# A new order of the same operations on TensorE, ScalarE, VectorE and GpSimd in a two-layer graph-attention kernel

**Profile.** How to read it: one execution, slowest core, us unless ns; L and a number is a source line. 1 busy time by engine, 2 the same in 40 slices (tenths; PEclk the granted TensorE clock), 3 DMA queues, 4 the chain that set the end, 5 groups by cost and what they waited for, 6 DMA issues and landing times.

```text
span 87.3 us, 1560 instructions; the slowest of 8 cores (85.8 to 87.7 us)
## 1 busy us (share of the span) xinstructions
PE 68.0 (78%) x512; PEld 38.8 (44%) x512; DVE 70.1 (80%) x155; ACT 54.5 (62%) x80; POOL 56.6 (65%) x73
## 2 busy tenths in 40 slices
PE   5989997569947599999869959999998949891000
PEld 5834434213310152595635736565644549580000
DVE  3706699999999999987999999999998784759500
ACT  6006099886948558467979964993799626058100
POOL 6702849999999992005999859954977622676400
PEclk9999999999999999999999999999999999999755
DMA  0998999994988649980000000000000000000440
GB/s 1 241 268 257 366 244 272 339 344 139 367 286 158 180 64 213 261 290 29 0 0 0 0 0 8 4 0 0 4 0 0 11 0 0 0 0 0 119 129 15
DMA packets 6429, 10.06 MB, mean 115 GB/s; under 512 B 400, under 2 KB 3856, under 8 KB 6416
## 3 DMA queue, kind: packets, MB, share of 16 engines
q1 hardware_dynamic: 5888, 9.65, 37.9%
q10 hardware_dynamic: 528, 0.26, 1.0%
HBM read 7.81 MB, written 2.10 MB: 113 GB/s over the span
## 4 chain that ended last, share of the span: by engine, by line
POOL 35%; DVE 16%; issue 14%; ACT 11%; POOLq 6%; PE 6%; DMA 5%; DVEq 1%
DVE TE L1318 12%; POOL ATM L1534 11%; POOL RAW L1568 8%; ACT TE L1089 6%; DMA early_in<-early 5%; POOL nrm L1606 3%; POOLq L1579 3%; POOL RES L1551 3%; POOL RS L1575 3%; POOL SPL L1556 3%; PE shared L594 2%; POOL ATM L1624 2%; POOLq L1574 2%; POOLq L1592 2%; ACT X L1098 1%
## 5 line engine op out<-in xcount | busy, mean ns | idle before, releaser
L1089 ACT ACTIVATE TE<-TE 128x1024 f32<-128x1024 f32 (+1 forms) x33 | 33.2, 1033 | 7.8 <-DVE TE L1318 6.2
L1340 DVE SCALAR_TENSOR_TENSOR TE<-ATM,early_in,scores 128x1024 f32<-128x1024 f32 (+1 forms) x17 | 19.8, 1209 | 1.1 <-PE scores L594 1.0
L1534 POOL TENSOR_TENSOR ATM<-RAW,ZB 128x512 f32<-128x512 f32 (+1 forms) x12 | 17.9, 1515 | 4.3 <-DVE ZB L1301 4.3
L1318 DVE SCALAR_TENSOR_TENSOR TE<-ATM,early_in,scores 128x512 f32<-128x512 f32 x24 | 16.3, 736 | 0.4 <-PE scores L717 0.4
L717 PE MATMUL scores<-QM,KF 32*128 32x512 f32 x64 | 9.1, 637 | 5.3 <-DVE TE L1318 5.2
L594 PE MATMUL scores<-QK 96*128 96x256 bf16 x64 | 9.4, 273 | 0.8 <-DVE TE L1340 0.6
L772 PE MATMUL outputs<-TE,V 128*32 128x256 f32 x128 | 8.2, 383 | 1.6 <-ACT OS L1082 0.9
L737 PE MATMUL outputs<-TE,V 128*32 128x512 f32 x64 | 8.5, 605 | 0.0
L594 PE MATMUL scores<-RAW,X 128*128 128x256 f32 (+1 forms) x24 | 8.2, 462 | 0.4 <-DVE X L1384 0.3
L594 PEld LDWEIGHTS scores<-QK 96*128 96x128 bf16 x64 | 5.6, 97 | 4.5 <-DVE TE L1340 2.5
L717 PEld LDWEIGHTS scores<-QM,KF 32*128 32x128 f32 x64 | 2.7, 183 | 9.2 <-DVE TE L1318 4.8
(11 more groups left out here) (147 smaller groups left out, 122.7 us busy)
## 6 DMA issues: line engine op xcount, KB each, us to landing
A<-adj SPq DMA_DIRECT2D x2, 1024.0 KB, 12.5
RAW<-adjT SPq DMA_DIRECT2D x3, 512.0 KB, 12.1
QK<-qk_parts SPq DMA_DIRECT2D x4, 384.0 KB, 6.6
fold_in<-folds SPq DMA_DIRECT2D x2, 512.0 KB, 10.3
qk_parts<-SPL SPq DMA_DIRECT2D x2, 384.0 KB, 3.2
RAW<-adjT SPq DMA_DIRECT2D x2, 256.0 KB, 5.4
qk_parts<-SPL SPq DMA_DIRECT2D x2, 256.0 KB, 3.6
early_in<-early SPq DMA_DIRECT2D x1, 388.0 KB, 4.1
```

What stands on the lines that cost most here:

```text
L1089: nc.scalar.activation(TE[s % RING][:, e * n:(e + 1) * n], TE[s % RING][:, e * n:(e + 1) * n], ACT.Exp).then_inc(exped, 1)
L1318: last = nc.vector.scalar_tensor_tensor(TE[k % RING][:, e * N:(e + 1) * N], edges, we[:, h:h + 1], scores_of(k)[:, e, :], ALU.mult, ALU.add)
L1340: nc.vector.scalar_tensor_tensor(TE[k % RING][:, e * n:(e + 1) * n], ATM[1][:, bass.ds(signs[h] + half * NT * HALF + e * n, n)], we[:, h:h ...
L1534: last = G_.tensor_tensor(ATM[b][:, to:to + n], RAW[b][:, half, a:a + n], ZB[b][:, half, a:a + n], op)
```

**Timings so far.**

| | before |
|---|---|
| time, median of 3 runs | 90.86 us (90.55 to 91.35) |
| the profiled execution | 90.08 us |
| its spans, eight cores | 85.8 to 87.7 us |
| PE busy (slowest core) | 68.0 us (78%) |
| DVE busy | 70.1 us (80%) |
| ACT busy | 54.5 us (62%) |
| POOL busy | 56.6 us (65%) |
| granted TensorE clock, mean of a core | 0.968 to 0.979 |

**Computes.**

```python
# layer 1, b = 16 graphs, n = 512, 8 heads of 16
q, k, v = (h @ W.T).reshape(b, n, H, HD).transpose(0, 2, 1, 3)   # for W_q, W_k, W_v
scores = einsum('bhid,bhjd->bhij', q, k) / sqrt(HD) + einsum('bij,h->bhij', adj, W_e[:, 0])
attn = softmax(where(adj != 0, scores, -inf), axis=-1)
x = layernorm(x + (attn @ v).transpose(0, 2, 1, 3).reshape(b, n, D) @ W_o.T)

# layer 2, 8 heads of 128
fp = (x @ fc_w + fc_b).reshape(b, n, 8, D).transpose(0, 2, 1, 3)
logits = (fp @ q_w + q_b) + swapaxes(fp @ k_w + k_b, -1, -2)
attn = softmax(leaky_relu(logits + (1 - adj) * -1e9, 0.01), axis=-1)
out = (attn @ fp).transpose(0, 2, 1, 3).reshape(b, n, 8 * D) @ fp_w + fp_b + x
x = layernorm(x + sigmoid(out))
```

**Change tried.** The calls are put in another order on each of the four engines; no operation is added, left out or changed in size, and the functions themselves stay as they are. On VectorE the bf16 masks of the second graph, the row maxima, `norms_out` and the block of checks stand at other places. On GpSimd `less_high` and `masks_row` alternate, `masks_half(0)` stands ahead of `fold_bias`, `root_norms` ahead of `first_deviations(0)`, and `first_deviations(3)` ahead of `rows_plus(2)`. On TensorE the folds of the weights stand earlier, with other work between the scores of two steps, and on ScalarE the copies out of PSUM and the `middle_part` calls move to match.

```diff
@@ TensorE (fast_tensor) @@
...
 project_v(0, M_BANK[0])
 scores_row(2)
+project_v(1, M_BANK[0])
+scores_row(3)
+fold_heads((0, 1))
 values_row(0)
-scores_row(3)
+scores_row(4)
+fold_heads((2, 3))
 values_row(1)
-project_v(1, M_BANK[0])
-scores_row(4)
+scores_row(5)
+fold_heads((4, 5))
 values_row(2)
-scores_row(5)
 values_row(3)
+fold_heads((6, 7))
 scores_row(6)
 values_row(4)
-fold_heads((0, 1))
-fold_heads((2, 3))
+fold_columns((7, 6, 5, 4))
 scores_row(7)
+fold_columns((3, 2, 1, 0))
+scores(16)
+largest_to_columns(0)
 values_row(5)
-fold_heads((4, 5))
-fold_heads((6, 7))
-scores(16)
+scores(17)
+scores(18)
 values_row(6)
-fold_columns((7, 6, 5, 4))
-fold_columns((3, 2, 1, 0))
-scores(17)
-largest_to_columns(0)
-scores(18)
-values_row(7)
 scores(19)
 scores(20)
-outputs_to_rows(0, 0)
-outputs_to_rows(0, 1)
 norms()
 scores(21)
+values_row(7)
+outputs_to_rows(0, 0)
+scores(22)
 values(0, (0, 1))
-scores(22)
+outputs_to_rows(0, 1)
 scores(23)
+values(0, (2, 3))
 normed_to_columns(0)
-values(0, (2, 3))
+scores(24)
 project_out(0)
+scores(25)
 outputs_to_rows(1, 0)
+largest_to_columns(1)
+values(1, (0, 1))
 outputs_to_rows(1, 1)
-scores(24)
-scores(25)
-values(1, (0, 1))
-values(1, (2, 3))
-largest_to_columns(1)
-normed_to_columns(1)
 scores(26)
 gather_both(0)
+values(1, (2, 3))
 scores(27)
-outputs_to_rows(2, 0)
-outputs_to_rows(2, 1)
+normed_to_columns(1)
 scores(28)
 project_out(1)
+outputs_to_rows(2, 0)
+scores(29)
 gather_both(1)
+scores(30)
+values(2, (0, 1))
+scores(31)
+outputs_to_rows(2, 1)
+gather_both(2)
 normed_to_columns(2)
-scores(29)
-values(2, (0, 1))
-scores(30)
 values(2, (2, 3))
-scores(31)
+gather_both(3)
 project_out(2)
 outputs_to_rows(3, 0)
-gather_both(2)
-gather_both(3)
 values(3, (0, 1))
...
 second_sums(0, 0)
+normed_to_columns(3)
 rows_in(0, 1)
-normed_to_columns(3)
-second_sums(0, 1)
 project_out(3)
 gather(1, 0, (0, 1))
+second_sums(0, 1)
 gather(2, 1, (0, 1))
...
 gather(1, 0, (3,))
-count_bad()
 gather(2, 1, (3,))
...
 second_sums(2, 1)
+count_bad()
 order_bad()
 
@@ ScalarE, start (fast_scalar) @@
...
 nc.scalar.activation(QM[1][:], M_BANK[0], ACT.Copy, scale=pmask[:, 1:2]).then_inc(q_odd, 1)
 high_q(O_BANK[:])
+exp(0)
 high_k(M_BANK[0])
-exp(0)
+copy_v(0, M_BANK[0])
 exp(1)
-copy_v(0, M_BANK[0])
+copy_v(1, M_BANK[0])
+exp(2)
 middle_part(0)
-exp(2)
-middle_part(1)
 exp(3)
 exp(4)
 exp(5)
+middle_part(1)
 exp(6)
-copy_v(1, M_BANK[0])
 exp(7)
 exp(8)
@@ ScalarE, rest @@
...
 exp(11)
 exp(12)
+folds_out()
+largest_out(0)
 exp(13)
 exp(14)
 exp(15)
+one_hot(0, 0)
 exp(16)
-folds_out()
-largest_out(0)
 exp(17)
-group_out(1)
 exp(18)
 exp(19)
-one_hot(0, 0)
-one_hot(0, 1)
+group_out(1)
 exp(20)
-normed_out(0)
 exp(21)
 exp(22)
+outputs_out(0)
+normed_out(0)
 exp(23)
-outputs_out(0)
+one_hot(0, 1)
+largest_out(1)
 first_rows(0)
-largest_out(1)
 exp(24)
+exp(25)
+one_hot(1, 0)
 normed_out(1)
-outputs_out(1)
-exp(25)
 exp(26)
 exp(27)
+exp(28)
+outputs_out(1)
+first_rows(1)
 normed_out(2)
-first_rows(1)
-exp(28)
-outputs_out(2)
 exp(29)
 exp(30)
+outputs_out(2)
 exp(31)
 gathered_out(0)
-one_hot(1, 0)
 outputs_out(3)
 first_rows(2)
@@ VectorE (fast_vector) @@
...
 bias_row(6)
 bias_row(7)
+bias_row(8)
+largest(0, 0)
+largest(0, 1)
 zero_edges(1, 0, 0, NT * HALF)
-bias_row(8)
 bias_row(9)
-largest(0, 0)
-zero_edges(1, 1, 0, NT * HALF)
 bias_row(10)
 bias_row(11)
-largest(0, 1)
+largest(0, 2)
 bias_row(12)
+largest(0, 3)
 bias_row(13)
-largest(0, 2)
 bias_row(14)
 bias_row(15)
-largest(0, 3)
 bias(16)
 bias(17)
 bias(18)
-largest(1, 0)
 bias(19)
 bias(20)
+zero_edges(1, 1, 0, NT * HALF)
 bias(21)
+norms_out()
+bias(22)
+largest(1, 0)
 normalise(0, range(G))
-bias(22)
+bias(23)
 largest(1, 1)
-bias(23)
-first_stats(0)
-norms_out()
-normalise(1, range(G))
 largest(1, 2)
 largest(1, 3)
+first_stats(0)
 bias(24)
+normalise(1, range(G))
 bias(25)
 bias(26)
 bias(27)
-normalise(2, range(G))
+bias(28)
 first_stats(1)
-bias(28)
 bias(29)
 bias(30)
+normalise(2, range(G))
 bias(31)
-normalise(3, (0,))
-first_stats(2)
 gaps_reached(dve)
 gaps_needed(dve)
+first_stats(2)
 gaps_met(dve)
+normalise(3, (0,))
 normalise(3, (1,))
...
 second_rows(0)
+second_rows(1)
 bad_out()
-second_rows(1)
 second_rows(2)
+flags_out()
 result(1)
-flags_out()
 result(2)
 
@@ GpSimd (fast_gpsimd) @@
...
 masks_row(0)
 less_high(0)
+masks_row(2)
 less_high(1)
-masks_row(2)
 masks_row(3)
 low_part(0)
+masks_row(1)
 low_part(1)
-masks_row(1)
+masks_half(0)
 fold_bias()
-masks_half(0)
+below_largest(0, 0)
 squares()
-below_largest(0, 0)
 below_largest(0, 1)
 masks_half(1)
+root_norms()
 first_deviations(0)
-root_norms()
 below_largest(1, 0)
+rows_plus(0)
 first_deviations(1)
-rows_plus(0)
 below_largest(1, 1)
+rows_plus(1)
 first_deviations(2)
-rows_plus(1)
+first_deviations(3)
 rows_plus(2)
-first_deviations(3)
 rows_plus(3)
```

**Outcome.** New time over old: 1.0155, so slower.

The changed kernel takes 92.44 us (median of 10 executions, 91.64 to 93.07) against 90.88 us for the kernel before beside it: the ratio is 1.0155, with a 95% interval of 1.0103 to 1.0207. It is slower, where 88.8 us had been forecast.

The account below looks back on a forecast made before the run. VectorE was taken as the bound, its last bias operations running back to back to 64.1 us. Terms: 0.8 + 0.5 + 1.0 - 0.2 = 2.1 us, so 90.86 - 2.1 = 88.8 us, range 87.0 to 91.0.

Parts of the forecast that it names:

- the deduction of 0.2 us for the later parts and the busier TensorE: Split parts reach DRAM later, may hold scores(16), and TensorE has more work between two steps: 0.2 us taken off.
- the strongest way to be slower: Later parts hold scores(16) by 2 us, checks hold first_rows(2) by another 2 us: 92.5 us; chance of slower 0.09.
- the gain: Time won back: 0.8 us on masks, 0.5 us on small operations such as checks, 1.0 us on the wait for scores.
- 2 us of hold by the checks: On VectorE near the end, checks ahead of the statistics of first_rows(2) could hold it by 2 us.
- The step on VectorE's stretched operations: VectorE operations stretched beside GpSimd's work: 0.8 us back on two bf16 masks, 0.5 us on small cases such as checks.
- The step on the scores' wait: In the second graph, scores(17) no longer stands behind sixteen fold matmuls on TensorE: 1.0 us back.
- The step on the end: Last exponentials follow VectorE closely, but checks delay first_rows(2); the tail starts earlier only by what VectorE gained.
- ScalarE's last copy of normalised rows: ScalarE's copy at 70.81 us, idle 2.01 us before it, should start some 2 us earlier.
- the tail behind the last statistics stays as it was: At the kernel's end, the tail behind ScalarE's copy at 70.81 us was claimed to stay the same.

**Why the prediction was wrong.**

The forecast was 88.8 us, faster by 2.1 us; the time was 92.44 us against 90.88 us.

**The main cause of the slower time** is a race between a transfer and step 16, the first step of the second graph. Step 16 needs queries and keys that are split in bf16 parts, written to DRAM and read back as stacked rows. The change uses up the slack of that transfer from both sides. It finishes the last split part later (`middle_part(1)` now stands behind `exp(5)`, `low_part(1)` behind `masks_row(1)`; 24.1 instead of 21.0 us on the cores shown), and it has TensorE ready for step 16 sooner (33.7 instead of 35.4 us). From the end of the last low part to where TensorE would begin step 16, the kernel before left 14.4 us, the changed kernel 9.5 to 9.7 us. The traces also have when the rows landed, waited for or not: 10.0 to 12.6 us behind the end of the part on the eight cores before, 8.6 to 13.1 us on 24 cores of the changed kernel, and 13.3 us at most on any core of all the kernels. So 14.4 us covers every traced core, and 9.5 us few: 20 of the 24 cores had some wait, up to 3.46 us.

| | room for the transfer, us | time against before |
|---|---|---|
| before | 14.4 | 1 |
| before, parts late | 12.1 | 0.9958 |
| new order, parts early | 11.8 | 0.9992 and 0.9995 |
| changed | 9.5 | 1.0155 and 1.018 |
| new order, parts later still | 7.2 | 1.0453 |

With the two calls moved back to where the parts are early, and all the rest of the new order kept, the kernel took 90.30 us where the changed one took 92.33 us on the same chip. With the parts 2.4 us later still it took 94.58 us. The late parts put into the old order alone cost nothing (0.9958), so it takes both sides. And 11.8 us is not free of the race either: with the parts early single cores still waited up to 1.45 us.

**Why it hits the time though the median core is no slower.** The time follows the slowest of eight cores, and the transfer's length differs from core to core and from execution to execution. In 29 executions of the changed kernel 51 of 232 cores spanned 88 us or more, in 73 of the kernel before 14 of 584. The median core was no slower: 86.3 us against 86.9 us on one chip. The trace of a typical core would have called the change a gain, and the mean of the cores a draw (86.7 against 86.8 us).

**The second toll is the clock.** On the core with the longest wait in the first trace, TensorE's clock fell to its lower level behind the wait: eight value matmuls took 1.93 instead of 1.07 us. From the first to the last bias operation of the second graph, a core of the changed kernel took 27.9 us with no wait or a short one, 28.6 us after a wait of 1.3 to 2.05 us at full clock, and 29.65 to 30.1 us where the clock had fallen too. So the fall costs about 1.1 to 1.5 us more. The Trainium skill (TensorE: Matmul & The Clock Gate, "Part 1: The HAM clock gate") says that the throttled state is the default and activity releases it; the trace agrees, in that before 79 us the lower clock (0.5) appears only behind a wait for the rows, and after 79 us on every core, where the kernel ends. But the length of the wait doesn't decide alone: a wait of 1.65 us was followed by it on one core, waits of 1.98 and 2.05 us on two others were not.

**The step of the prediction that failed, and made the kernel slower,** is the deduction of 0.2 us for the later parts and the busier TensorE. On one chip the late parts cost 2.0 us. The mechanism was named, in the strongest way to be slower, with 2 us of hold on step 16; the sum took it as almost nothing, without setting the length of the transfer against the room for it. That length was in the old trace: 10.0 to 12.6 us on its eight cores. The second step that failed is the gain: 2.3 us were added up, and with the parts early, where only the gains are left, the time was that of the kernel before (0.9992 and 0.9995). Of the 3.6 us between 88.8 and 92.44 us, the missing gain is the larger share; without the late parts the forecast would still have been 2 us too low. That the way to be slower had 92.5 us, next to the measured time, is luck: it took the full gains as made, and 2 us of hold by the checks, which cost nothing measurable on the way to the end.

**The step on VectorE's stretched operations was right in kind and nearly in size.** The two 128x512 masks went from 2.13 to 1.54 us (0.6 us, where 0.8 us was forecast) and the small check from 0.65 to 0.17 us. In all VectorE was busy 68.5 us instead of 69.9 us (mean of eight cores). The Trainium skill (SBUF — State Buffer, "SBUF: two separate sides") explains such rows by one port pair of VectorE and GpSimd, which one of them holds for a whole instruction. The trace agrees: the mask takes 0.42 us alone, and two of them beside GpSimd's subtractions of 1.2 and 1.3 us took 2.13 us.

**The step on the scores' wait missed.** One wait of 1.0 us, ahead of the second step of the second graph, was to go. On a core without a late transfer VectorE waited 0.79 us for scores and 0.48 us for transposes instead.

**The step on the end missed too.** The last exponentials were to follow VectorE closely; they end 2.80 us behind its last bias operation, where it was 2.1 us before. It did not matter: with one exponential moved ahead they ended 0.9 us closer, and the statistics of the last rows started no sooner. Nor did putting the statistics of rows 2 (the third of four blocks of rows) ahead of half of the checks move them. What is left in that stretch is the checks and the last normalisation behind them; no run took those apart. ScalarE's last copy of normalised rows, which was to start some 2 us sooner, starts 6.76 us behind the last bias operation, where it was 6.7 to 7.05 us before. And it was wrong that the tail behind the last statistics stays as it was: it grew from 9.96 to 10.53 us, as GpSimd now computes the last rows' deviations before it prepares rows 2 for the last gathers. With that one swap undone (and the parts early) the tail took 9.86 us; in the time this isn't clear (ratio 0.9935 against 0.9992, with overlapping intervals, and medians of 90.09 and 90.07 us).

**Where the forecast gain went, with the parts early.** Step 16 of VectorE starts 1.84 us sooner than before (mean of eight cores, 35.19 against 37.03 us). Of that, 0.6 us is a mask of the second graph that had only been moved behind it. From step 16 to the last bias operation the new order takes 1.08 us more (27.92 against 26.84 us): 0.89 us more busy time, that mask among it, and 0.19 us more idle time. The tail takes 0.57 us more, the stretch between the two 0.1 us less. What is left is 0.3 us in the trace. Over all executions on one chip the slowest core's span fell by 0.6 us (87.0 against 87.6 us) and the time by nothing (90.30 against 90.29 us): the time was 3.3 us above the slowest span with the new order and 2.8 us with the old one, and no run shows why.

**Open**: why the new order's time lies further above its slowest span; why the kernel with the parts early and one late exponential moved ahead (`exp(29)`) was 0.7% slower; and why the read back from DRAM takes so much longer on some cores.

**What to carry to other kernels.**

For a transfer that overlaps with compute, work out the room from the last producer to the first consumer, before and after the change, and hold it against the slowest core's round trip, not the usual one; a reorder can eat that room from both ends, each harmless alone. Where the time is the slowest of several cores, read all cores: an unchanged median with a wider spread is a loss. And a wait of TensorE can cost more than its length, since the matmuls behind it may run at the lower clock: here 1.1 to 1.5 us more.

**What the runs showed of the hardware.**

The same round trip (split parts to DRAM and back as stacked rows, from the end of GpSimd's last part to the landing of the rows that step 16 needs) took 8.6 to 13.1 us on 24 traced cores of the changed kernel. The spread comes from the read more than from the writes: the last write had landed 4.7 to 6.1 us behind the part, and the read of 384 KB issued behind it took 3.9 to 8.0 us. The Trainium skill (DMA: Bandwidth & Descriptors, "Latency and other measured facts") gives HBM accesses of 0.2 us on average and 2 us at high load. The core's DMA moved 232 to 254 GB/s meanwhile (31 to 38 us on the slowest core after), but no run changed the load, so whether it makes the spread is not shown.

The clock fell behind waits of TensorE of 1.65, 2.31, 2.61 and 3.46 us and behind all eight of 2.37 to 5.82 us, and stayed up behind those of 1.69, 1.98 and 2.05 us.
